# A fused transformer layer: one of six copies of turned probabilities goes from ScalarE to VectorE, and VectorE's side work changes its place

### What does this kernel compute?

```python
# x: (8, 512, 512)
x = x + 0.5 * ffn(layernorm(x))
x = x + attention(layernorm(x))
x = x + 0.5 * ffn(layernorm(x))
# attention
q = h @ w_q.T; k, v = split(h @ w_kv.T, 2)        # 16 query heads of 32, one key and one value head
q, k = rotary(q * s), rotary(k * s)
p = softmax(where(causal, -max, einsum("bnih,bjh->bnij", q, k)))
out = einsum("bnij,bjd->bind", p, v) @ w_proj.T + b_proj
```

### Which lines change?

Of the six turned blocks of a group, one (row block 2, block 1) is copied by VectorE, between the two square transposes, and no longer by ScalarE; each of the two engines has a semaphore of its own for its copies, and TensorE waits for the one that concerns it. VectorE's side work changes its order: the statistics go from units 2, 5, 6, 9 to 3, 4, 5, 7; the normalisations from 10, 10, 12, 13 to 10, 11, 12, 13, at the end of the unit; the rotation of the keys from unit 9 to 8; the aggregation of the statistics from 9 to 8; the scaling of the output now comes behind the drain of the projection. The first turning of the normalised input goes from unit 10 to 11 (on TensorE; ScalarE's and GpSimd's parts of it one unit later, as before). The load of batch 3 is issued right behind that of batch 2.

```diff
-            TURN_X, TURN_KV, KEYS, TURN_K = {10: 0, 12: 1, 13: 2, 14: 3}, 1, 9, 10
+            ON_VECTOR = ((), (), (1,))
+            TURN_X, TURN_KV, KEYS, TURN_K = {11: 0, 12: 1, 13: 2, 14: 3}, 1, 8, 10
-            STATS, LAST_STAT, NORMALISE = {2: 0, 5: 1, 6: 2, 9: 3}, 9, {10: (0, 1), 12: (2,), 13: (3,)}
+            STATS = {3: 0, 4: 1, 5: 2, 7: 3}
...
                 load(2)
+                load(3)
                 for B in range(BATCHES):
                     for hg in range(NHG):
                         turn_long(B * NHG + hg)
-                        if B == 0 and hg == 1:
-                            load(3)
...
# TensorE, turn_probs
-                    ps = take_turn(("p", K, j), pt_copied, copies_of(K, j))
+                    ps = take_turn(("p", K, j), *copies_of(K, j))
# TensorE, weigh
-                            pe.wait_ge(pt_copied, blocks_before(K))
+                            pe.wait_ge(pt_scalar, blocks_before(K, by_scalar))
+                            pe.wait_ge(pt_vector, blocks_before(K, by_vector))
# ScalarE, step
                     exps(K + 1, 2)
-                    if blocks:
+                    if 0 in mine:
                         copy_turned(K, 0)
                     exps(K + 1, 3)
-                    for j in range(1, blocks):
-                        copy_turned(K, j)
+                    if 1 in mine:
+                        copy_turned(K, 1)
+                    if 2 in mine:
+                        copy_turned(K, 2)
# VectorE
+                def copy_turned(K, j):
+                    v.wait_ge(p_turned, turned_by(K, j))
+                    v.tensor_copy(pt[:, PLACES[row_of(K)][j]], bank_of["p", K, j][:, :].rearrange("p (s n) -> p s n", n=P)).then_inc(pt_vector, 1)
...
                 def step(K):
                     mask_scores(K + AHEAD - 1, range(HG))
                     if k % TT == TT - 1:
                         turn_squares(K + 1, 0)
+                    if 1 in mine:
+                        copy_turned(K, 1)
+                    if k % TT == TT - 1:
                         turn_squares(K + 1, 1)
+                    if nxt < BATCHES and k == KEYS:
+                        keys(nxt)
+                    drain_projection(B, k)
+                    if k % TT == TT - 2:
+                        invert_sums(K // TT)
                     if k % TT == 0 and K > 0:
                         scale_output(K // TT - 1)
                     if k in STATS:
                         stat(nxt + 1, STATS[k])
-                    if k == LAST_STAT:
+                    if k == 8:
                         ln_aggregate(v, nxt + 1 + m0, slot_of(nxt + 1))
-                    if nxt < BATCHES and k == KEYS:
-                        keys(nxt)
-                    for t in NORMALISE.get(k, ()):
-                        if nxt < BATCHES or t < 2:
-                            normalise(nxt + 1, t)
-                    drain_projection(B, k)
-                    if k % TT == TT - 2:
-                        invert_sums(K // TT)
+                    if k + 1 in TURN_X and (nxt < BATCHES or TURN_X[k + 1] < 2):
+                        normalise(nxt + 1, TURN_X[k + 1])
                     if nxt == BATCHES and k - 1 in CUT_NEXT:
                         cut_next(CUT_NEXT[k - 1])
```

More of the change, by code:

```diff
@@ L239, in macaron_kernel @@
         pt3_loaded = sem("pt3_loaded")
-        pt_copied = sem("pt_copied")
+        pt_scalar = sem("pt_scalar")
+        pt_vector = sem("pt_vector")
         pv_done = sem("pv_done")
@@ L947, in in_pieces, with blocks_before, by_vector, by_scalar @@
                 return ap.rearrange("p (c n) -> p c n", n=32)
-            def blocks_before(K):
-                one = [blocks_of(i) for i in ORDER]
+            def blocks_before(K, of):
+                one = [sum(1 for j in range(blocks_of(i)) if of(i, j)) for i in ORDER]
                 return K // TT * sum(one) + sum(one[:K % TT])
             def turned_by(K, j):
-                return blocks_before(K) + j + 1
+                return blocks_before(K, lambda i, j: True) + j + 1
+            def by_vector(i, j):
+                return j in ON_VECTOR[i]
+            def by_scalar(i, j):
+                return j not in ON_VECTOR[i]
             def copies_of(K, j):
-                return blocks_before(K) + j + 1
+                i = row_of(K)
+                mine = by_vector if by_vector(i, j) else by_scalar
+                return (pt_vector if mine is by_vector else pt_scalar,
+                        blocks_before(K, mine) + sum(1 for n in range(j + 1) if mine(i, n)))
             bank_of = {}
@@ L1360, in copy_turned @@
                     a.wait_ge(p_turned, turned_by(K, j))
-                    a.copy(pt[:, PLACES[row_of(K)][j]], bank_of["p", K, j][:, :].rearrange("p (s n) -> p s n", n=P)).then_inc(pt_copied, 1)
+                    a.copy(pt[:, PLACES[row_of(K)][j]], bank_of["p", K, j][:, :].rearrange("p (s n) -> p s n", n=P)).then_inc(pt_scalar, 1)
                 def drain_sums(G):
@@ L1380, in step @@
                     nxt = B + 1
-                    blocks = blocks_of(row_of(K))
+                    mine = [j for j in range(blocks_of(row_of(K))) if by_scalar(row_of(K), j)]
                     if nxt < BATCHES:
@@ L1537, in step @@
                     B, k = divmod(K, UNITS)
-                    nxt = B + 1
+                    i, nxt = row_of(K), B + 1
+                    mine = () if i == LONG else ON_VECTOR[i]
                     mask_scores(K + AHEAD - 1, range(HG))
```

### What does the profiler show before the change?

How to read it: one execution, slowest core, us unless ns; L and a number is a source line. 1 busy time by engine, 2 the same in 40 slices (tenths; PEclk the granted TensorE clock), 3 DMA queues, 4 the chain that set the end, 5 groups by cost and what they waited for, 6 DMA issues and landing times.

```text
span 2670.6 us, 40299 instructions
## 1 busy us (share of the span) xinstructions
PE 2628.3 (98%) x14816; PEld 2116.6 (79%) x14816; DVE 1869.7 (70%) x3474; ACT 1112.7 (42%) x2376; POOL 305.6 (11%) x318
## 2 busy tenths in 40 slices
PE   8999999999999999899999999999999999999999
PEld 6888888888888888667777668888888888888887
DVE  6667766776676667778888885667766776677665
ACT  4333333333333332678888893333333333333332
POOL 0000000000000001655555520000000000000000
PEclk9999999999999999999999999999999999999999
DMA  4211421241123110445555564211411241123100
GB/s 142 86 51 53 152 69 47 63 160 48 47 80 141 48 47 32 143 125 161 159 159 159 159 190 139 88 51 54 158 63 47 61 161 48 47 75 115 47 16 32
DMA packets 181223, 248.68 MB, mean 93 GB/s; under 512 B 10304, under 2 KB 100672, under 8 KB 180800
## 3 DMA queue, kind: packets, MB, share of 16 engines
q1 hardware_dynamic: 181056, 246.46, 29.2%
HBM read 175.11 MB, written 71.30 MB: 92 GB/s over the span
## 4 chain that ended last, share of the span: by engine, by line
PE 91%; DVE 5%; ACT 1%; issue 1%; POOL 1%; DMA 1%; SPq 0%; DVEq 0%; POOLq 0%; ACTq 0%
PE bank L465 51%; PE bank L486 25%; PE bank L1256 3%; PE bank L1194 3%; PE bank L1217 3%; PE bank L1226 2%; DVE probs L1483 2%; PE bank L1244 1%; DVE probs L1493 1%; PE bank L343 1%; PE bank L1169 1%; DVE qtmp L1469 0%; PE bank L1202 0%; PE bank L502 0%; ACT probs L1356 0%
## 5 line engine op out<-in xcount | busy, mean ns | idle before, releaser
L465 PE MATMUL bank<-xnt_h,wgu_h 128*128 128x512 f32 x2048 | 798.9, 390 | 4.3 <-ACT sg L583 2.8
L465 PE MATMUL bank<-xnt_l,wgu_h 128*128 128x512 f32 x2048 | 797.5, 389 | 0.0
L465 PE MATMUL bank<-xnt_h,wgu_l 128*128 128x512 f32 x2048 | 797.3, 389 | 0.0
L658 DVE TENSOR_TENSOR h<-bank,sg 128x512 f32<-128x512 f32 x256 | 176.7, 690 | 538.7 <-PE bank L465 525.0
L465 PEld LDWEIGHTS bank<-xnt_h,wgu_h 128*128 128x128 f32 x2048 | 384.9, 188 | 85.9 <-ACT sg L583 3.7
L465 PEld LDWEIGHTS bank<-xnt_h,wgu_l 128*128 128x128 f32 x2048 | 384.9, 188 | 80.0
L465 PEld LDWEIGHTS bank<-xnt_l,wgu_h 128*128 128x128 f32 x2048 | 385.0, 188 | 79.6
L587 ACT ACTIVATE mag<-h 128x512 f32<-128x512 f32 x256 | 162.0, 633 | 672.7 <-DVE h L658 672.7
L486 PE MATMUL bank<-wd_h,hs_h 128*128 128x512 f32 x1008 | 392.2, 389 | 0.0
L486 PE MATMUL bank<-wd_h,hs_l 128*128 128x512 f32 x1008 | 392.1, 389 | 0.0
L486 PE MATMUL bank<-wd_l,hs_h 128*128 128x512 f32 x1008 | 392.1, 389 | 0.0
(11 more groups left out here) (137 smaller groups left out, 3073.7 us busy)
## 6 DMA issues: line engine op xcount, KB each, us to landing
raw_gu<-in_w_gu SPq DMA_DIRECT2D x128, 512.0 KB, 5.1
raw_d<-in_w_d SPq DMA_DIRECT2D x128, 256.0 KB, 2.6
squares<-probs SPq DMA_DIRECT2D x128, 256.0 KB, 4.2
pt<-squares SPq DMA_DIRECT2D x32, 1024.0 KB, 5.5
x_mid<-x_sb SPq DMA_DIRECT2D x64, 256.0 KB, 2.7
x_squares<-xs SPq DMA_DIRECT2D x48, 256.0 KB, 4.2
xs<-x_squares SPq DMA_DIRECT2D x12, 1024.0 KB, 5.5
x_sb<-x_mid SPq DMA_DIRECT2D x10, 1024.0 KB, 6.3
```

Of the source, the lines that this page charges most:

```text
L465: last = pe.matmul(ps, w[:, r, kind, k], xs[:, b, k], start=(i == 0), stop=(i == 3 * KD - 1))
L658: v.tensor_tensor(h[:, r], bank[UP + r % 2][:, :], sg[:, r % 2], ALU.mult).then_inc(h_done, 1)
```

### How long did it take before?

| quantity | value |
|---|---|
| time, median of 3 (lowest to highest) | 2672.55 us (2671.01 to 2673.12) |
| profiled execution: its own time | 2672.55 us |
| profiled execution: span | 2670.6 us |
| granted TensorE clock, mean | 0.997 |
| busy over the span: PE, PEld, DVE, ACT, POOL | 98%, 79%, 70%, 42%, 11% |
| 1300 to 1400 us (attention): PE, PEld, DVE, ACT, POOL busy | 98.5, 71.0, 84.5, 81.0, 51.7 us |

### Faster or slower?

Run time went up by 1.3%.

The changed kernel takes 2707.93 us (median of 4, 2704.32 to 2709.27) against 2671.78 us of the kernel before in the same comparison: ratio 1.0132, 95% interval 1.0117 to 1.0146, so about 35 us slower and 6 us above the upper end of the range. The profiled execution's span grows from 2670.6 to 2704.7 us, by 34.1 us.

A forecast was written before the change was run, and what follows sets the result against it. It took VectorE's stretch between projection drain and masks, where TensorE waits, to bound the attention phase. 15 x 1.3 = 20 us, some 2 us in the last batch, net about +20 us: 2691 us, range 2674 to 2702 us.

The forecast's parts named there:

- Slower was forecast: Attention phase: VectorE work added between projection drain and masks moves the end nearly one for one; chance of slower 0.78.
- the estimates of 0.65 and 0.69 us: VectorE's stretch before the masks: turned-block copy about 0.65 us, statistics tile 0.69 us, together 1.3 us at each site.
- The forecast's terms, 20 and 2 us: Attention phase: 15 sites x 1.3 us = 20 us, plus some 2 us in the last batch with its shorter drain.
- The step that failed: unit 11: ScalarE's copy saved TensorE's gap, about 0.5 us, 3.5 us over seven; expected back as a wait for VectorE.
- The step that was sized too small: the last batch: Last batch, whose drain is shorter: some 2 us more.
- fifteen sites: Two sites in each of seven batches, units 3 and 7, and a third in batch 0, unit 11; 1.3 us each.
- The strongest case for a faster kernel: VectorE slack behind the drain, ScalarE's relief cutting waits before transposes: 32 x 0.4 = 13 us faster, about 2660 us; chance 0.14.

### Why the direction was right and the size too small

**The direction was right, for the reason given.** Slower was forecast because two pieces of VectorE's side work, a PSUM copy and a statistics tile, were put between the drain of a query projection and the masks that TensorE's next scores wait for. That is the main cause of the outcome: these sites cost 15.6 of the 34.3 us by which the attention phase grew in the profiled execution, and TensorE's waits for masks over the whole phase grew from 12.0 to 38.3 us. A unit is four heads by one row block; a batch has 16, in groups of four. In units 3 and 7 of the first seven batches the time of a group grew from 15.52 to 16.71 and from 15.12 to 16.30 us. With the copy moved alone each of them grew by 0.60 us (kernel +0.37%), with the statistics moved alone by 0.59 us (kernel +0.18%). Both stand in the chain of waits with 0.57 us; the estimates of 0.65 and 0.69 us came from whole instruction times, which overlap their neighbours. The forecast's terms, 20 and 2 us, add up to 22 us; its figure of 2691 us is 18.5 us above the kernel before.

**It was the place, not the load on VectorE.** With as many copies of the same size put ahead of the projection's drain, where VectorE stood idle, three groups of four kept their length within 0.02 us in nearly all of the first seven batches. In the fourth the copied bank was wanted at once, 0.62 us in each of six batches, 3.7 us; that kernel took 4 us more in the median. Its profiled execution, 9 us longer, lost another 3.5 us in the last batch, so that there the place is not all.

**The step that failed: unit 11 (six batches).** TensorE had a gap of about 0.5 us there for ScalarE's copy of the turned input. The prediction let this gap come back as a wait for the one normalisation that now lands in front of VectorE's transposes, and so counted nothing. It measured 1.08 us a batch, 6.5 us in all. Two things were overlooked. The second normalisation went from unit 10, where it filled a wait of VectorE ahead of the drain, to the end of unit 11, behind masks, transposes and copy, and TensorE waits 0.36 us for it to turn the input in unit 12. And the first turning of the input, now in unit 11, wants the bank that VectorE's copy has to drain between the transposes: 0.87 us.

With the two normalisations back in unit 10 the group took 17.13 us instead of 17.77 (16.69 before the change), and TensorE still waited 0.64 us for the bank. With the rotation of the keys back in unit 9 it took 17.58 us. Of the 1.08 us the normalisations are thus worth 0.64 and the keys 0.19; the rest was seen only as the wait for the bank. With the copy back on ScalarE the group took 17.77 us too, but by other waits: 0.74 us for masks behind the keys, 0.47 us for a bank that ScalarE drains, 0.17 us for the second normalisation. The saving on ScalarE was real, 12 us of busy time, and none of it reached the end: its waits for TensorE and VectorE grew from 61 to 105 us.

**The step that was sized too small: the last batch.** 2 us were forecast, with a shorter drain as the only reason given, and 8.9 us measured. There the projections of the next queries are gone, and TensorE has less work beside VectorE's stretch. Of its three groups the first loses its time with a wait for a DMA; in the second about half of the loss is the clock, in the third most of it. The last batch of the changed kernel in three periods (us, busy time and instructions of the engines, then three numbers: the granted clock, the DMA share and GB/s), first the kernel before:

```profile
1554.10:1569.15 15.05, 13.42 (x157) 9.43 (x153) 11.11 (x38) 12.49 (x41) 2.49 (x3) 0.89 0.78 267
1569.15:1582.58 13.43, 11.80 (x155) 8.53 (x153) 12.84 (x40) 13.15 (x41) 2.50 (x3) 1.00 0.57 159
1582.58:1596.77 14.19, 12.23 (x155) 8.52 (x153) 13.48 (x46) 13.82 (x43) 4.43 (x5) 1.00 0.50 150
```

```profile
1579.44:1596.86 17.42, 13.29 (x152) 9.52 (x152) 11.50 (x39) 12.86 (x41) 2.49 (x3) 0.90 0.81 257
1596.86:1613.41 16.55, 13.41 (x156) 9.85 (x152) 13.88 (x43) 12.51 (x40) 2.50 (x3) 0.90 0.41 123
1613.41:1631.05 17.64, 14.67 (x153) 10.26 (x153) 13.32 (x46) 13.00 (x41) 3.89 (x5) 0.81 0.43 119
```

The clock column goes from 0.89, 1.00, 1.00 to 0.90, 0.90, 0.81. In the last of the three periods the chain shows it piece by piece:

```profile
1616.56 2.09 PE bank L1227 x8
1618.65 1.90 PE bank L1236 x8
1620.55 3.66 PE bank L1267 x12
```

At full clock the same pieces took 1.14, 1.02 and 2.76 us elsewhere in this trace: 2.7 us of this period's 3.45 us are the lower level of the clock, after waits of TensorE of up to 1.6 us in it; in the period ahead of it 1.6 of 3.12 us, counted in the same way. A second execution bears this out: with the keys' rotation put back in unit 9, which changes nothing in the last batch, the last group had the same waits and took 14.89 us at a granted clock of 1.00. That is 2.75 us less than 17.64 us, and 0.70 us more than before the change. The first of the three holds a wait of VectorE of 5.0 us for the DMA that stores the squares, 3.2 us before the change. In all five kernels with copies on VectorE that wait was 4.5 to 6.6 us and the period 1.6 to 4.9 us longer than before; in the two without them it was 3.6 and 3.7 us, and the period kept its length. The copies ahead of the drain, away from the transposes, had it too, 4.5 us. How a copy on VectorE delays that DMA was not tried. The Trainium skill, "TensorE: Matmul & The Clock Gate", Part 1, says that the array's clock is 1.2 GHz when it has been idle and 2.4 GHz when busy; the pieces here, at 1.3 to 1.9 times their usual length, agree with these two levels.

**A smaller miss: batch 0.** The keys' rotation, moved into unit 8, came ahead of masks that TensorE waited for, 4.47 us in a piece, and TensorE then ran at its lower level, 2.09 us for score matmuls that took 1.14 us elsewhere; with the rotation back in unit 9 that group took 18.08 us instead of 22.42 and the next one gave 2.6 us of it back, at a granted clock of 0.83 instead of 1.00. Net 1.8 us, of the 2.3 us that the change lost late in batch 0.

**The sum.** Forecast 20 us at fifteen sites and 2 us in the last batch; measured 15.6 us at fourteen, 6.5 us in unit 11, 2.3 us late in batch 0, 0.9 us in unit 15, 8.9 us in the last batch. The strongest case for a faster kernel was slack of VectorE behind the drain. There was none in units 3 and 7; there is some in unit 15, where the masks were ready 3.2 us early and the change cost 0.12 us.

What stays open is how the last batch's 8.9 us split in an average execution. In their profiled executions the copy alone lost 3.9 us there, the statistics alone 4.4 us and the new order, which contains the statistics, 2.1 us; the clock falls in different periods in different kernels, and nothing was run that holds the clock while the waits stay. Open too are the share of the turning of the input, moved by one unit, and of the earlier load of batch 3, which were not put back by themselves.

### What carries over to other kernels?

Before work goes to an engine that is idle part of the time, find out where in its program order that idle time lies: a copy of 0.69 us ahead of the drain cost nothing in three places of four, 0.57 us between a drain and the masks that the next scores wait for cost 0.60 us each time. Follow each moved piece to its own consumer too: the normalisation, the keys and the PSUM bank that TensorE wanted next cost 6.5 us here, as much as eleven of the moved copies. And price the stretch with the least TensorE work by itself; there longer waits can cost twice, once as waits and once in the clock (2.75 us in one group here).

### What did the runs show of the hardware?

The sum of two 128x128 tiles in the keys' rotation took 0.29 us on VectorE, and 1.24 us in batch 0, the only batch in which a GpSimd operation of 128x512 with two inputs (part of splitting the weights in two) ran beside it. All eight in the changed kernel (duration ns min/median/max, first and last start):

```profile
L1466 DVE TENSOR_TENSOR krot<-krot x8: 291/292/1244, 1065.4 to 1546.6; 128x128 f32<-128x128 f32 x8
```

The kernel before has the same in its batch 0, where GpSimd split the attention output: 1.26 us at most and 0.29 us in the median. In the new order without the copy, a product of 128x128 that began beside GpSimd's work on the queries took 1.10 us in seven batches:

```profile
L1443 DVE TENSOR_TENSOR krot<-kvtok,rot_k x8: 291/1099/1106, 1065.8 to 1538.6; 128x128 f32<-128x128 f32 x8
```

The Trainium skill, "GPSIMD Engine Reference", section "1. Specifications", says that GpSimd shares its SBUF interface with VectorE and that instructions of VectorE with two SBUF inputs contend for it; these have two, and the traces agree. The copies from PSUM, in contrast, took 0.65 to 0.69 us in all 32 cases.
